# One-hot rows of 129 columns from key numbers in three runs of 43, one instruction for each row, and four scaled rows added into one block of PSUM columns

**Trace summary.** How to read it: one execution, slowest core, us unless ns; L and a number is a source line. 1 busy time by engine, 2 the same in 40 slices (tenths; PEclk the granted TensorE clock), 3 DMA queues, 4 the chain that set the end, 5 groups by cost and what they waited for, 6 DMA issues and landing times.

```text
span 9530.5 us, 146092 instructions
## 1 busy us (share of the span) xinstructions
PE 7921.6 (83%) x32094; PEld 5856.2 (61%) x32094; DVE 7192.1 (75%) x38094; ACT 5596.1 (59%) x10084; POOL 7081.0 (74%) x7318
## 2 busy tenths in 40 slices
PE   8878788888888888888888888888888888688863
PEld 6666565666656566665666656566665666456631
DVE  2677878787787877888778887877878777777665
ACT  3555565666656566565666656666665666556532
POOL 0777777777777777777777777777777777777777
PEclk8888899999999999999999989999999999889876
DMA  1334445555554555555555555545555555554543
GB/s 33 105 106 131 132 137 152 151 147 149 152 150 148 149 145 154 150 150 150 150 149 150 149 149 149 155 143 149 151 149 153 152 145 149 140 149 132 140 128 101
DMA packets 983202, 1339.57 MB, mean 141 GB/s; under 512 B 599121, under 2 KB 730578, under 8 KB 967570
## 3 DMA queue, kind: packets, MB, share of 16 engines
q0 software_dynamic: 350208, 956.77, 35.3%
q1 hardware_dynamic: 632082, 373.03, 13.8%
HBM read 1203.41 MB, written 126.62 MB: 140 GB/s over the span
## 4 chain that ended last, share of the span: by engine, by line
POOL 60%; issue 20%; PE 11%; DVE 6%; ACT 2%; DMA 1%; POOLq 1%; SPq 0%; DVEq 0%; ACTq 0%
POOL ring L489 60%; DVE ring L1402 1%; PE bank_a L566 1%; PE bank_c L566 1%; DMA ring<-in_experts,expert 1%; PE bank_u L685 1%; PE bank_c L598 1%; PE bank_b L578 1%; PE bank_d L706 1%; PE bank_s L653 1%; PE bank_a L607 1%; PE bank_b L607 1%; PE bank_d L724 0%; DVE half_u L1237 0%; PE bank_a L598 0%
## 5 line engine op out<-in xcount | busy, mean ns | idle before, releaser
L489 POOL DMA_INDIRECT ring<-in_experts,expert x7296 | 7078.4, 970 | 2436.2 <-issue 2398.7
L1402 DVE CUSTOM_DVE_ANT_0 ring<-ring,tok 128x128 f32<-128x128 f32 x7296 | 1619.8, 286 | 724.7 <-DMA ring<-in_experts,expert 704.9
L685 PE MATMUL bank_u<-ring,ident 128*128 128x512 f32 x1824 | 1050.5, 662 | 153.7 <-ACT ring L968 111.0
L968 ACT ACTIVATE ring<-ring,val 128x128 f32<-128x128 f32 x3648 | 1148.0, 390 | 46.3 <-DVE val L1416 46.2
L959 ACT ACTIVATE gelu<-dot 128x16 f32<-128x16 f32 x456 | 98.3, 216 | 1614.3 <-DVE dot L1402 1613.6
L1425 DVE SCALAR_TENSOR_TENSOR acc<-ring,val,acc 128x128 f32<-128x128 f32 x3192 | 903.4, 344 | 12.6 <-DVE val L1416 0.3
L566 PE MATMUL bank_a<-h,dw 128*128 128x256 f32 x3584 | 833.7, 384 | 9.6 <-issue 7.6
L566 PEld LDWEIGHTS bank_a<-h,dw 128*128 128x128 f32 x3584 | 690.9, 193 | 226.6 <-issue 132.6
L566 PE MATMUL bank_c<-h,dw 128*128 128x256 f32 x3584 | 815.9, 378 | 0.0
L706 PE MATMUL bank_d<-dense_q,down 128*128 128x256 f32 x1792 | 555.5, 437 | 296.5 <-DVE dense_acc L1358 225.6
L578 PEld LDWEIGHTS bank_b<-mean_w,square 128*128 128x128 f32 x3072 | 408.4, 203 | 542.8 <-ACT square L902 496.6
(11 more groups left out here) (199 smaller groups left out, 15837.3 us busy)
## 6 DMA issues: line engine op xcount, KB each, us to landing
ring<-in_experts,expert POOLq DMA_INDIRECT x7296
masks_d<-staged SPq DMA_DIRECT2D x112, 1024.0 KB
mask<-masks_d SPq DMA_DIRECT2D x224, 512.0 KB
down<-in_down_t SPq DMA_DIRECT2D x448, 128.0 KB
up<-in_up_b SPq DMA_DIRECT2D x448, 128.0 KB
out<-outt SPq DMA_DIRECT2D x114, 64.0 KB
xin<-in_x SPq DMA_DIRECT2D x32, 200.0 KB
w<-in_w SPq DMA_DIRECT2D x2, 1536.0 KB
```

Source lines behind the costliest of these rows:

```text
L489: pool.indirect_dma_start(ring[:, slot % RING, k, :], None, t["experts"], bass.IndirectOffsetOnAxis(ap=expert[:, g % 2, col:col + 1], axis=0),
L685: mm(bank_u[:, :].rearrange("p (k d) -> p k d", d=DIM), ident[:, :], ring[:, slot % RING, ON_DVE:TOPK, DIM:2 * DIM], start=(head == 0), st ...
L968: last = activate(up_row, up_row, ACT.Copy, scale=val[:, pair % 2, col:col + 1])
L1402: last = v.tensor_tensor_reduce(ring[:, r, k, 0:DIM], ring[:, r, k, 0:DIM], tok[:, g % 2, 0:DIM], 1.0, 0.0, ALU.mult, ALU.add, d[:, col:co ...
```

**Timings so far.**

| what | value |
|---|---|
| time, median of 3 | 9510.27 us (9505.07 to 9510.91) |
| profiled execution, its own time | 9532.29 us |
| its span in the profile | 9530.5 us |
| TensorE matmul busy | 7921.6 us (83%), x32094 |
| VectorE busy | 7192.1 us (75%), x38094 |
| ScalarE busy | 5596.1 us (59%), x10084 |
| GpSimd busy | 7081.0 us (74%), x7318 |
| chain that ended last | POOL 60%, issue 20%, PE 11%, DVE 6%, ACT 2% |
| reduction of `bank_u` into `summed_t` (L1438) | 114 of 691 ns |
| mean granted TensorE clock | 0.911 of full speed |

**Computes.**

```python
s, idx = jax.lax.top_k(sub_scores, K)
...
indices = jnp.take_along_axis(all_idx, best_pos, axis=-1)
w_down = w_down_embed[indices]
w_up = w_up_embed[indices]
x = jnp.einsum('nd,nhkd->nhk', q_tok, w_down)
x = jax.nn.gelu(x)
vals = x * jax.nn.softmax(best_s, axis=-1)
out = jnp.einsum('nhk,nhkd->nd', vals, w_up)
```

**Modification.** Three things change. (1) The key numbers 0 to 128 lie in three runs of 43, one unused column apart, in place of one run of 128; the one-hot rows are written 129 columns wide, without a gap, and TensorE reads the first 128 of them. (2) The four rows of `hot_a` are made by four tensor-scalar instructions in place of one tensor-tensor instruction over 512 columns. (3) TensorE adds the four scaled rows of a slot by four matmuls of 128 columns into the same 128 columns of `bank_u`, in place of one matmul of 512 columns into four blocks. So VectorE no longer reduces four blocks at a tile's end; it adds `bank_u` to `summed_d` directly.

```diff
+RUNS, RUN = 3, 43
+HOT = RUNS * RUN
...
-        key_iota = sb("key_iota", [P, NKEY])
+        key_iota = sb("key_iota", [P, RUNS, RUN + 1])
...
-        hot_a = sb("hot_a", [P, 2, 4, NKEY])
-        hot_b = sb("hot_b", [P, 2, 2, NKEY])
+        hot_a = sb("hot_a", [P, 2, 4, HOT])
+        hot_b = sb("hot_b", [P, 2, 2, HOT])
...
-            pool.iota(key_iota[:, :], pattern=[[1, NKEY]], base=0, channel_multiplier=0,
+            pool.iota(key_iota[:, :, 0:RUN], pattern=[[RUN, RUNS], [1, RUN]], base=0, channel_multiplier=0,
...
-                mm(bank_u[:, :].rearrange("p (k d) -> p k d", d=DIM), ident[:, :],
-                   ring[:, slot % RING, ON_DVE:TOPK, DIM:2 * DIM], start=(head == 0), stop=(head == PH - 1))\
-                    .then_inc(row_summed, 1)
+                for k in range(ON_DVE, TOPK):
+                    last = mm(bank_u[:, 0:DIM], ident[:, :], ring[:, slot % RING, k, DIM:2 * DIM],
+                              start=(head == 0 and k == ON_DVE), stop=(head == PH - 1 and k == TOPK - 1))
+                last.then_inc(row_summed, 1)
...
-                              hot_b[:, j % 2, i, :], hot_a[:, j % 2, 2 * i:2 * i + 2, :], start=True, stop=True)
+                              hot_b[:, j % 2, i, 0:NKEY], hot_a[:, j % 2, 2 * i:2 * i + 2, 0:NKEY], start=True, stop=True)
...
-                step(v.tensor_tensor(hot_a[:, j % 2, :, :], key_iota[:, :].unsqueeze(1).broadcast_to([P, 4, NKEY]),
-                                     col_a[:, 4 * seat:4 * seat + 4].unsqueeze(2).broadcast_to([P, 4, NKEY]), ALU.is_equal))
+                for i in range(4):
+                    step(v.tensor_scalar(hot_a[:, j % 2, i, :], key_iota[:, :, 0:RUN],
+                                         col_a[:, 4 * seat + i:4 * seat + i + 1], None, ALU.is_equal))
                 for i in range(2):
                     p = 2 * seat + i
-                    last = v.tensor_scalar(hot_b[:, j % 2, i, :], key_iota[:, :], col_bw[:, 0, p:p + 1],
+                    last = v.tensor_scalar(hot_b[:, j % 2, i, :], key_iota[:, :, 0:RUN], col_bw[:, 0, p:p + 1],
                                            col_bw[:, 1, p:p + 1], ALU.is_equal, ALU.mult)
...
                 dve.wait_ge(row_summed, at(9, q * GSLOTS + ((g + 1) * PH + RING)))
-                v.tensor_reduce(summed_t[:, :], bank_u[:, :].rearrange("p (k d) -> p d k", d=DIM), AX.X, ALU.add)\
-                    .then_inc(sum_read, 1)
                 after(s)
-                dve.wait_ge(sum_read, at(26, q * GTILES + (g + 2)))
-                s = step(v.tensor_tensor(summed[:, :], summed_d[:, :], summed_t[:, :], ALU.add))
+                v.tensor_tensor(summed[:, :], summed_d[:, :], bank_u[:, 0:DIM], ALU.add).then_inc(sum_read, 1)
...
-                after(s)
+                dve.wait_ge(sum_read, at(26, q * GTILES + (g + 2)))
                 v.tensor_tensor(outt[:, g % 2, :], summed[:, :], tok[:, g % 2, DIM:2 * DIM], ALU.add)\
                     .then_inc(out_ready, 1)
```

More of the change, by code:

```diff
@@ L248, in build @@
         summed_d = sb("summed_d", [P, DIM])
-        summed_t = sb("summed_t", [P, DIM])
         summed = sb("summed", [P, DIM])
```

**Predicted.** The prediction took GpSimd's 7296 gathers to bound the kernel. Less colliding with one-hot instructions took off 50 us, and added VectorE and TensorE work stayed off the path: 9510 - 50 = 9460 us, range 9425 to 9535.

**After the run.** Faster: a run takes 0.64% less time than it did.

The kernel with the change took 9447.74 us (median of 4, 9445.88 to 9450.6), and the kernel before 9509.24 us beside it. The ratio is 0.9936, 95% interval 0.9919 to 0.9953: 61.5 us less.

The account below looks back on a forecast made before the run.

Parts of the forecast that it names:

- What bounds the kernel: GpSimd's 7296 gathers fill 9514 us of the span; time changes only through gathers, their gaps or ring slots freed late.
- The gain: Gathers beside one-hot sets: most of the collision with one-hot instructions ends with their new form, 50 us off.
- the surplus of gathers: Gathers beside sets take 14 to 17 ns more, over about 5900 gathers some 80 us, mostly from one-hot instructions.
- bursts: Bursts and masks in the body were taken to keep a part of the some 80 us, so only 50 came off.
- the rule that it named: On VectorE, a tensor-scalar in a two-port mode shuts GpSimd out for its whole instruction; gathers 975 against 958 ns.
- VectorE's work: One-hot rows cost 225 to 290 us more, less 79 us of reductions, under the 705 us wait for gathered rows.
- TensorE's work: Adding scaled rows: four matmuls, 0.85 us a slot for 0.66; 350 us more over 1824 slots, off the path.

**Why the prediction was right.**

- **The main cause.** The old `hot_a` was one VectorE tensor-tensor instruction of 689 ns with two SBUF inputs. A GpSimd gather that started while it ran was in most cases held until about 127 ns before its end. 269 gathers started in it, 234 of them were held, and the 269 together were 56.6 us longer, 210 ns on average. GpSimd's row of gathers sets the time: in the kernels before and after and in six variants between them the time less the gathers' own is 2448 to 2454 us. After the change 375 gathers start inside the new `hot_a` instructions and none is more than 4 ns longer. With that part of the change made alone the kernel took 9450.6 us beside 9506.3 us, 55.7 us less (ratio 0.9943, interval 0.9926 to 0.996), and the whole change brought 61.5 us (0.9936). It was the two inputs in SBUF and not the length alone: a tensor-tensor of 687 ns in the same trace, with one of its inputs in PSUM, held none of 280 gathers.
- **What bounds the kernel.** The prediction said that GpSimd's 7296 gathers in a row set the time and that only their length matters, as long as ring slots come free. That held. The gathers' own time fell from 7078 to 7001 us, the gaps stayed at 2436 and 2431 us.
- **The gain.** The prediction took the surplus of gathers in stretches where sets of one-hot rows are made, put most of it down to the one-hot instructions and took off 50 us. It gave the surplus as some 80 us; its own figures, 14 to 17 ns over 5900 gathers, make 83 to 100. 61.5 us came. The time of a gather, start to start, fell to 1.264 us with sets and 1.263 us in the body, the level of the stretch before the sets before the change (1.262). So bursts (the dense computation that uses the masks made from the one-hot rows) and mask transfers, for which it had left about 30 us, kept almost nothing of it: this step missed. The kernel before showed it already. From 8300 to 9300 us it runs bursts and makes no sets, and a gather took 1000/791 = 1.264 us there. In the traces the one-hot instructions held gathers for 56.6 + 6.0 = 62.6 us before and 0.1 us after.
- **Which instruction.** The prediction did not part `hot_a` from `hot_b`, and the rule that it named was that of the tensor-scalar, which is `hot_b`. That one is real but small: 6.0 us of held gathers before, 0.4 us at most with rows in three runs, and `hot_b` changed alone gave 9505.48 us beside 9506.3 us, no difference (0.9989 to 1.0008). So the place was found by comparing stretches, and the size came near because the change rewrote `hot_a` too. By the rule that the prediction named, `hot_b` alone would have brought about 6 us; that the 50 us came is in this respect luck. The Trainium skill ("SBUF — State Buffer", Who interferes with whom) also states the rule that fits the main cause: a VectorE instruction with two SBUF inputs contends with a GpSimd instruction that reads SBUF. The trace agrees, 210 ns on average for the 269 gathers that start in the old `hot_a`; each reads its row numbers from SBUF (`expert` in the program). Where one input lay in PSUM, none of 280 was held.
- **VectorE's work.** The prediction forecast 225 to 290 us more for the one-hot rows; it was 815 - 577 = 238 us. It forecast that this and the lost reduction of 79 us would fit into the 705 us in which VectorE waited for gathered rows; 502 us of that wait are left, and GpSimd's waits for VectorE were 0.3 us at most at a time.
- **TensorE's work.** This step was mis-sized. It expected 350 us more of matmul time for adding the scaled rows, 0.85 us for each of 1824 slots (one head's eight gathered rows). It was 27 us more (1050.5 to 1077.3 us), and TensorE's busy time as a whole did not rise (7921.6 and 7907.2 us). What rose was the time of weight loads, 361 to 1050 us, which run under the matmuls. The prediction had kept this term off the path, so its sum did not suffer.
- **The sums are no gain.** Made alone in the kernel before, the adding of scaled rows by four matmuls into one block, with the reduction gone, took 9524.7 us beside 9506.3 us, 0.2% more (1.0012 to 1.0031), though no engine on the path got work. Those 18 us are longer gathers: their own time was 7070.7 us, against 7051.5 us in the kernel where only the rows of `hot_b` were changed, whose time was that of the kernel before. Beside the trace of the kernel before, the gathers' excess over the median was 14.1 us more, 8.8 of them under the old `hot_a` (65.4 us in place of 56.6). With the new `hot_a` no such loss shows: the whole change is no slower than the new `hot_a` by itself. Why the gathers met VectorE's instructions less well, whether by the removed reduction or by other moments of the sums, is not settled.
- **Why three runs of 43.** With the 129 numbers in one run the changed kernel took 9458 us beside 9506 us for the kernel before (0.9952, interval 0.9935 to 0.9968). The six instructions of a set were faster, 305 and 355 ns in place of 340 and 399, and held gathers again, 6.0 + 5.1 = 11 us in all. The gain was 48 us, where three runs brought 61.5 us, and the two medians are 10 us apart. The two intervals overlap, so the difference in time is likely and not shown; that gathers are held is shown by the trace.

**What to carry to other kernels.**

Where one engine's row of equal instructions sets the time, look at the spread of their durations, and sort the long ones by what the neighbour runs at their start, not by what overlaps them. An instruction off the path can hold one that is on it, and splitting it or giving it a slower form can be the gain, if its engine has the time to spare: here 186 us more work on VectorE for `hot_a` (309 to 495 us) bought 55.7 us of the kernel. Look as well at what is left: in the kernel after, the gathers that start under a VectorE instruction are still 99.6 us longer than the median, and 97.2 us of that lies under instructions with two SBUF inputs, above all the adding of scaled rows (36.0), the dot products (29.7) and the making of `hit` (16.5). Change one part at a time: of the three parts here one carries all of the gain that is clear of noise.

**What the runs showed of the hardware.**

- Two properties of a VectorE instruction make it hold a gather. Two SBUF inputs: instructions of 285 ns lengthened gathers by 51 ns on average, while instructions of 340 ns with one input in three runs held none of 375. The faster form of a tensor-scalar: one over 516 columns, 483 ns in the median, lengthened gathers by 73 ns on average. The Trainium skill ("SBUF — State Buffer", Who interferes with whom) has both rules, the second for a tensor-scalar in a two-port mode; the traces agree with both, if the faster form is such a mode.
- The hold goes both ways. 26 gathers that started within 43 ns of the old `hot_a`'s start were not longer, and `hot_a` itself ran 722 to 766 ns there in place of 685.
- Length costs more than in proportion. The same 512 columns with two inputs lengthened gathers by 56.6 us as one instruction of 689 ns and by 15.9 us as four of 285 ns, and the kernel took 9472 us beside 9509 us with them. That is 126 and 9 ns for one instruction, 14 times; the square of the length less 127 ns, an estimate from the holds in the kernel before, gives 13 times.
- A fit of gather lengths on overlapping instructions named the wrong one (`hot_b` 51 us, `hot_a` 26), since `hot_b` always runs directly behind `hot_a` and so under the tail of every gather that `hot_a` held. Sorting by the instruction that runs at the gather's start gave `hot_b` 6.0 us and `hot_a` 56.6.
- Four matmuls of 128 columns with the same weights took nearly as long as one of 512 (1077 and 1050 us for 1824 slots); 689 us more of weight loads did not show in TensorE's busy time.
